# A two-layer attention kernel: the engine orders laid down with other durations for VectorE's first pass, a shift for each kind of step, and a larger cost for switching on TensorE

**Profile.** One profiled execution on the slowest core, in us unless ns is written; L12 is line 12 of the kernel. 1 busy time (PEld: TensorE's weight loads), 2 busy tenths in 40 slices (PEclk: granted clock), 3 DMA queues, 4 the chain that ended last, 5 costly groups with the idle time before them and its releaser, 6 DMA issues.

```text
span 2152.5 us, 60527 instructions
## 1 busy us (share of the span) xinstructions
PE 1751.0 (81%) x22741; PEld 1083.3 (50%) x22741; DVE 1412.8 (66%) x4683; ACT 1067.2 (50%) x1749; POOL 1030.7 (48%) x1453
## 2 busy tenths in 40 slices
PE   3696888887698989788898978799787877987876
PEld 2363444444465656355464635455453645665443
DVE  4856775768467676767677676768676656636553
ACT  2263554554456555545465544555454444553422
POOL 5054345364326253744637374564626444364842
PEclk9697998998899999899999988999998988998988
DMA  8226455344445544354554454455453555366310
GB/s 185 64 71 152 110 133 126 79 88 100 102 108 122 129 116 108 99 126 120 119 132 116 108 127 116 106 141 127 114 121 90 138 129 136 95 168 163 119 56 27
DMA packets 201537, 246.71 MB, mean 115 GB/s; under 512 B 28119, under 2 KB 162824, under 8 KB 195104
## 3 DMA queue, kind: packets, MB, share of 16 engines
q1 hardware_dynamic: 190300, 226.12, 43.8%
q0 software_dynamic: 7168, 14.69, 2.4%
q10 hardware_dynamic: 3780, 2.03, 0.4%
HBM read 148.69 MB, written 91.71 MB: 112 GB/s over the span
## 4 chain that ended last, share of the span: by engine, by line
PE 32%; POOL 19%; DMA 14%; DVE 12%; issue 11%; SPq 9%; ACT 2%; POOLq 0%; DVEq 0%; ACTq 0%
DMA q_stack<-q_bounce 7%; PE single L1309 7%; DMA h_sorted<-normed,rows_u 5%; SPq L1070 4%; POOL normed L1623 4%; PE banks L1275 3%; PE banks L1248 3%; DVE top L1832 3%; PE banks L1281 3%; PE banks L1365 3%; POOL y_rows L1723 3%; DVE near_sum L1849 2%; PE banks L1384 2%; POOL h_sorted L1713 2%; POOL rstd L1619 2%
## 5 line engine op out<-in xcount | busy, mean ns | idle before, releaser
L1518 ACT ACTIVATE probs<-banks 128x1024 f32<-128x1024 f32 (+2 forms) x768 | 665.5, 881 | 438.4 <-PE banks L1286 243.2
L1832 DVE TENSOR_REDUCE top<-banks 128x2 f32<-128x768 f32 (+3 forms) x384 | 392.2, 1043 | 190.4 <-PE banks L1254 186.3
L1248 PE MATMUL banks<-k_stack,q_stack 60*128 60x384 bf16 (+3 forms) x2048 | 295.7, 321 | 140.4 <-DMA q_stack<-q_bounce 80.6
L1309 PE MATMUL single<-probs,v_aug 128*32 128x512 f32 (+3 forms) x4096 | 394.3, 472 | 5.5 <-ACT probs L1518 4.0
L1275 PE MATMUL banks<-q_stack,k_stack 63*128 63x512 bf16 (+3 forms) x2048 | 309.7, 312 | 62.6 <-ACT probs L1518 26.8
L1689 POOL CAST m_parts<-top 128x16 bf16<-128x16 f32 x128 | 33.1, 259 | 521.2 <-DVE top L1832 317.2
L1849 DVE CUSTOM_DVE_ANT_0 near_sum<-banks,bias_qk,far_max 128x256 f32<-128x256 f32 x512 | 227.7, 482 | 9.0
L1248 PEld LDWEIGHTS banks<-k_stack,q_stack 60*128 60x128 bf16 x2048 | 94.6, 96 | 261.9 <-issue 138.3
L1838 DVE TENSOR_REDUCE far_max<-banks 128x2 f32<-128x256 f32 (+1 forms) x256 | 141.8, 554 | 102.0 <-PE banks L1248 101.4
L1281 PE MATMUL banks<-bias_two,pieces_bf 64*128 64x144 bf16 (+4 forms) x4096 | 201.5, 217 | 0.0
L1275 PEld LDWEIGHTS banks<-q_stack,k_stack 63*128 63x128 bf16 x2048 | 101.5, 94 | 192.8 <-issue 63.1
(11 more groups left out here) (175 smaller groups left out, 3118.3 us busy)
## 6 DMA issues: line engine op xcount, KB each, us to landing
wbuf<-in_expert_weights SPq DMA_DIRECT2D x163, 384.0 KB
k_stack<-k_bounce SPq DMA_DIRECT2D x64, 384.0 KB, 7.9
q_stack<-q_bounce SPq DMA_DIRECT2D x64, 384.0 KB, 9.3
k_bounce<-k_parts SPq DMA_DIRECT2D x64, 192.0 KB
q_bounce<-q_parts SPq DMA_DIRECT2D x64, 192.0 KB
h_sorted<-y_tiles SPq DMA_DIRECT2D x48, 256.0 KB, 2.8
h_tiles<-h_sorted SPq DMA_DIRECT2D x147, 64.0 KB, 1.9
y_sorted<-y_tiles SPq DMA_DIRECT2D x33, 256.0 KB, 4.0
```

What stands on the lines that cost most here:

```text
L1248: ins = mm(slot[:, e, keys * pr:keys * (pr + 1)], q_stack[p][rows(e, FIXED), pair, P * tile:P * tile + P], k_stack[p][rows(e, FIXED), pair ...
L1309: ins = mm(single[32 * j:32 * j + 2 * VCOL, P * kt:T], v_flat[WHEN[b, l] % 2][:, at:at + 2 * VCOL], probs[:, prob_index(b, l, g, kt) % PBU ...
L1518: nc.scalar.activation(dst, src, ACT.Exp, scale=SCALE).then_inc(exp_done, 1)
L1832: nc.vector.tensor_reduce(dst, scores, AX_X, ALU.max).then_inc(maxed[1], 1)
```

**Timings so far.**

| | before |
|---|---|
| time, median of 3 runs | 2160.78 us (2151.61 to 2160.97) |
| profiled execution, its own time | 2154.27 us |
| its span | 2152.5 us |
| TensorE matmul busy | 1751.0 us (81%) |
| VectorE busy | 1412.8 us (66%) |
| ScalarE busy | 1067.2 us (50%) |
| GpSimd busy | 1030.7 us (48%) |
| mean granted TensorE clock | 0.912 |

**Reference program.**

```python
# x: 16 batches x 512 tokens x 128 channels, 16 heads of 8
def attn(x):                         # layer 0: rotary, relative bias, causal
    q, k = rotary(heads(x @ Wq + bq)), rotary(heads(x @ Wk + bk))
    att = (einsum(q, k) + bias) / sqrt(8)
    att = softmax(where(causal, att, -inf))
    return merge(att @ v) @ Wp + bp

def ffn(x):                          # layer 1: causal attention, then 8 experts, top 2
    x = x + attention(layernorm(x), wq, wk, wv, wo, bo)
    h = layernorm(x)
    scores = h @ gate_w              # softmax over the 2 largest
    return x + sum_over_top2(prob * ((silu(h @ w1[e]) * (h @ w2[e])) @ w3[e]))

x = x + layernorm(attn(layernorm(x)))
x = x + layernorm(ffn(layernorm(x)))
```

**Change tried.** A table `SHIFT` of sixteen constants moves the nominal times of some kinds of steps, for the sort only. The durations that `parts_of` gives to VectorE in the first pass of layer 0 are other ones. `SWITCH`, what `in_time` adds to the place of a step that would have TensorE go between the wide kinds (max, exp) and the others, is 7 and not 5. In `needs`, TensorE's part of "project_v" now also waits for the last "values" of the attention two before, as ScalarE's part did. No instruction is added, removed or resized: only orders and banks differ.

```diff
-SWITCH = 5
+SWITCH = 7
...
+SHIFT = {"context_back": 0.003, "up": 0.015, ("values", 1): 0.046, ("exp", 0): -0.059, ("turn_max", 0): 0.014,
+         "norm": -0.023, "mul": 0.014, "down": 0.026, ("split_max", 0): -0.031, ("exp", 1): -0.074, "turn_h": -0.02,
+         "attended": 0.025, ("max", 1): -0.011, ("max", 0): 0.02, ("values", 0): -0.001, "gather": -0.051}
+
+
+def moved(step):
+
+    kind = step[0]
+    return SHIFT.get((kind, step[2]) if kind in ("max", "exp", "values", "split_max", "turn_max") else kind, 0.0)
...
-    steps = [s for _, s in sorted(steps, key=lambda s: s[0])]
+    steps = [s for _, s in sorted(steps, key=lambda s: s[0] + moved(s[1]))]
...
-        dve = (0.29, 0.48, 0.69, 0.82)[tile] * 2 * pairs if l == 0 else (0.7, 1.22, 0.95, 1.22)[tile]
+        dve = (0.36, 0.5, 0.76, 0.9)[tile] * 2 * pairs if l == 0 else (0.7, 1.22, 0.95, 1.22)[tile]
...
     elif kind == "project_v":
         if engine == "pe":
             out.append((("to_channels", b, l), "act"))
-        elif older:
+
+        if older:
             out.append((("values", *older, GROUPS - 1, NT - 1), "pe"))
```

**Outcome.** Change in run time: -1.3%.

| | before | after |
|---|---|---|
| time, median | 2158.43 us (4 runs) | 2127.34 us (4 runs, 2116.99 to 2137.29) |
| ratio after to before | | 0.9867, 95% interval 0.9828 to 0.9906 |
| profiled execution, its own time | 2154.27 us | 2116.99 us |
| its span | 2152.5 us | 2115.2 us |
| TensorE matmul busy | 1751.0 us | 1735.4 us |

The kernel became 31 us faster by the medians. The profiled execution after is the fastest of its four, so the two traces are 37.3 us apart and show the difference some 6 us too large.

What follows compares the result with a forecast made beforehand. The prediction took TensorE to bound the kernel. Its terms, 24 us at turn_max plus 6 at the stacked queries less a charge of 10, gave 20 us off 2160.8: likeliest 2141 us, range 2112 to 2174.

Steps and rivals of the forecast that it cites:

- only idle time can be won: TensorE: matmuls busy 1751.0 of 2152.5 us; instructions stay the same, so only some 401 us idle can be won.
- the durations bring the gain at turn_max: Layer 0's first pass on VectorE: old plan too short, TensorE sent to turn_max too early; about 24 us back.
- the new one should fill that place with other work: At turn_max, the new order should give TensorE other work until the maxima exist; about a third of 72.4 us.
- the wait of turn_max for the split: TensorE's turn_max waits for GpSimd's split of the maxima, 72.4 us in 31 waits; 24 us expected back.
- the wait for the stacked queries: A new attention's first pass waits for stacked queries and keys, 80.6 us in 16 waits; 6 us counted as gain.
- the norms moved up: Norm steps move up 0.023 of an attention, 1.5 us; at most 25 us over 16 stacked-queries waits, 6 counted.
- The wait for the norms: TensorE's idle time at the norms, which the forecast put at 33.0 us.
- the earlier second pass and the dearer switch cost 10 us: Exp 4 to 5 us earlier, nearer its maxima; larger SWITCH lets ready small steps wait longer; 10 us charged.
- The strongest way to end slower: Exp takes TensorE's place, 32 attentions wait 1 us more, no turn_max gain: about 2190 us; slower by over 0.5%: 0.20.

**Why the prediction was right in its time and wrong in its cause.**

**The main cause.** The kernel became 31 us faster (0.9867 of before, 0.9828 to 0.9906) chiefly through the table of shifts, which moves the nominal times of kinds of steps by up to 0.074 of an attention, 5 us. The whole change without it ran at 1.0003 of before, the table alone at 0.9928. All seven kernels with a table of such shifts ran at 0.9944 or less; of the four without one, three ran at 1.0000 or more. The added wait of project_v (in the plan, TensorE takes it only once ScalarE may copy its product) is a likely, smaller part: alone it ran at 0.993, and the change without it at 0.9902. Over the eleven kernels of the study a table goes with 1.0 to 1.2 points less time and the wait with 0.5 to 0.7, whichever the other is, which together make more than the 1.3 that were measured. These are averages: a random jitter of 0.2 us in the nominal times moved both the kernel before (1.0077) and the changed one (0.9944 against 0.9867) by 0.8 points. The part of the wait is no larger than that and isn't shown apart. With the same jitter in both, after to before is 0.9868.

**That only idle time can be won.** The forecast held that the same instructions take the same busy time and that only TensorE's 401 us without a matmul were to be had. Of the 37.3 us between the two traces 21.7 are less idle time (401.5 to 379.8 us), 15.6 are less busy time (1751.0 to 1735.4). In the total the granted clock isn't the reason: 1671 matmuls began while it stood at 0.5 of full speed (1.2 GHz) before and 1826 after, and these took 237.6 us of the busy time before and 237.0 after. The 15.6 us are in what began at full speed (2.4 GHz), and why isn't shown. In single kinds of steps the clock does show. The busy time of the values steps fell by 9.8 us, most of it in their widest form, at the same count. Before:

```profile
L1309 PE MATMUL single<-probs,v_aug 128*32 128x512 f32 x1024 | 155.1, 677 | 0.8 <-issue 0.8
```

After:

```profile
L1322 PE MATMUL single<-probs,v_aug 128*32 128x512 f32 x1024 | 146.8, 647 | 4.9 <-ACT ctxT L1539 4.6
```

Of this form 168 matmuls began at the lower level before and 100 after, and there one takes 1030 ns, against some 607 at full speed: 68 times 0.42 us is 29 of the 31 us by which their summed durations fell. Other steps met the lower level more often instead ("up", the experts' first product, 80 times before and 127 after).

Over the eleven orders of these 22,741 matmuls that were traced, busy time ran from 1735.4 to 1766.7 us. The Trainium skill ("Perfetto Trace Analysis", at its opening) calls matmul busy time a bad metric for how close a kernel is to roofline, because matmuls are pipelined. That it is no fixed measure of the work, the traces show, with 31 us between orders of the same matmuls; but the clock has a large part in this (the matmuls begun at the lower level took 237.0 us of it in the order with the least busy time and 290.8 in the one with the most), and the part of pipelining is not parted from it here.

**That the durations bring the gain at turn_max.** This is the step that failed: "the new one should fill that place with other work", counted at 24 us. The arithmetic behind it was right: VectorE's first pass takes 370 to 909 ns a head, near the new plan's 360 to 900, and the old plan had 61 us less over the kernel. But the wait of turn_max for the split rose, from 72.4 us in 31 waits to 93.9 in 36. With the old durations put back into the changed plan it was 95.4 us, and the kernel took 2113.12 us, faster than with the new ones. Truer durations brought nothing that the chip shows. Nor did that wait rank the kernels: it was 78.6 us in the change without shifts, the slowest of those with any of the four edits, and 93.9 us in the changed kernel, 31 us faster. TensorE's order is fixed, so a wait that goes at one step can let the next begin earlier and meet its own. With the wait of project_v alone added to the kernel before, the wait for the stacked queries fell by 16.9 us (80.6 to 63.7) and that of turn_max rose by 14.7 (72.4 to 87.1). The size of one row in the waits isn't the time to be had from it.

**That the wait for the stacked queries gives 6 us.** It fell from 80.6 to 76.3 us, near enough; that the norms moved up did it isn't shown. The wait for the norms fell from 33.0 to 29.5.

**That the earlier second pass and the dearer switch cost 10 us.** The sign was wrong for exp. With the shifts of exp as the only ones, 4 and 5 us earlier, the changed plan ran at 0.9847 of before; with none at 1.0003. Why isn't shown: the wait for the stacked queries fell from 100.9 to 85.5 us between these two, half of the 33 us between them, and the rest is spread. Nor is exp the only way to it: with the same sixteen amounts dealt to other kinds, where exp of layer 0 hardly moves, it was 0.986. What the tables of shifts have in common that helps stays open. The switch cost wasn't run by itself; with the durations it made the wait alone slower (1.0003 against 0.993) and the shifts alone faster (0.9902 against 0.9928), both within what a jitter does.

**That the wait of project_v needs no term.** The forecast read the last hunk and gave it no price, since no instruction changes. In the trace of before, products of project_v stood in one of seven PSUM banks for 283 us in all, until ScalarE could copy them, and for 7 us after. With that hunk alone the kernel was 15 us faster; put out of the whole change it cost 8 us (2135.67 against 2127.34). Both are within what a jitter does. Nor may its size be read from the held time: the change without it holds a bank for 416 us and is still faster than the hunk alone, and with the hunk alone TensorE's waits for banks not yet read in the two passes fell only from 100.0 to 94.9 us.

**The sum.** 24 + 6 - 10 = 20 us was forecast and 31 measured, inside the range. The nearness is owed to terms that were wrong in opposite directions: 24 us from a cause that gave nothing, a charge of 10 where there was a gain, and nothing for an edit that may be worth 8 to 15. That the time came inside the range is luck. The strongest way to end slower, exp moved up and each attention 1 us longer, didn't come.

**What to carry to other kernels.**

Where a program lays down the orders, judge a change to it by more than one order: here 0.2 us of jitter in the nominal times moved the kernel by 16 us, half of what the change gave, and what stands clear of it is the difference between seven kernels with a table of shifts and four without. Look also at what a plan takes early: one that takes each step as soon as it is ready computes a product long before its reader may take it, and here this held a bank for up to 64 us. The plan's own end moved by it, from 2183.7 to 2160.5 us. And before pricing a wait from its row, ask what the engine would meet next; here the row that the forecast priced grew by 21.5 us while the kernel became 31 us faster.

The last end in the plan that `in_time` makes can be set beside the chip. In us it is 2183.7 for before, 2177.4 for the change without shifts, 2160.5 for the wait alone, 2130.6 for the change, 2114.2 with the old durations. These five come in the order in which they ran (2158.4, 2158.8, 2141.1, 2127.3, 2113.1 us), but for the first two, which ran alike. Two others break the order: the dealt shifts, with 2167.1 planned and 2125.85 run, and the shifts of exp alone, with 2157.7 and 2125.68. The jittered change, planned at 2151.2, ran at 2142.12. The plans also differ in the durations that they assume, so their ends aren't quite like for like.

**What the runs showed of the hardware.**

The same matmuls meet the lower clock more or less often in different orders. In the trace of the change without shifts 2144 of them began at 0.5 of full speed, and in the jittered kernel before 2142, against 1671 before and 1826 after. Their busy time was 1766.7 and 1762.7 us, of which 290.8 and 284.3 in matmuls begun at the lower level, against 237.6 before and 237.0 after. Each of these is one execution, but the other runs agree on the clock: its mean was 0.901 to 0.910 in the ten runs of the change without shifts and 0.902 to 0.909 in the four of the jittered kernel before, with medians of 0.9045, against 0.905 to 0.917 with a median of 0.911 in 28 runs of the kernel before. With the kernel before, these two are the slowest of the study. A part of what they lose against the changed kernel comes as busy time, not as a wait that a row names.

The time of one and the same order moves with the clock, too: of those 28 runs, the nine at 0.913 or more had a median of 2151.5 us, the eight at 0.909 or less 2159.4.

In the trace of the kernel before, a values matmul that began at the lower level took 833 ns on average, and 439 ns at the full one, forms mixed; in the widest form it was 1030 and 608 ns.
